# One bias table for each attention step, another bank for the second dense group, and transposes between dense groups

## The chip, the cores and the metric

The kernel runs on the 8 cores of one Trainium2 chip, one launch, the same program on each core. A time is device microseconds of the slowest core. Before the change the median of 3 runs is 994.11 us (994.08, 994.11 and 1022.89).

## The reference, cut to what matters

One layer: sliding-window attention, residual and layer norm, then a dense product with a mixture of low-rank experts, residual and layer norm.

```python
# x: [8192, 2048] f32 as given; H = 32 heads of D = 64, window 512
q, k, v = x @ Wq, x @ Wk, x @ Wv
scores = q_blocks @ k_of_previous_and_own_block.T * 64**-0.5 + bias   # bias[h, distance]
scores = where(0 <= distance < 512 (and, in block 0, own block only), scores, -1e30)
m = max(scores.max(-1), sink)
p = exp(scores - m);  denom = p.sum(-1) + exp(sink - m)
x1 = layernorm(x + (p @ v / denom) @ Wo)
logits = x1 @ router_w.T          # 8 experts, the best 2, weights normalised
Ax = x1 @ lora_A                  # 8 experts of rank 16
x2 = layernorm(x1 + x1 @ weight.T + (Ax * w) @ lora_B * 2)
```

The bias is the same function of the distance for every query, so its table for a head can be read from one row with a shift of one element for each of 128 partitions. x is one sequence of 8192 tokens, of which each core has 1024 of its own, two blocks of queries, and 512 halo tokens ahead of them. On core 0 there is nothing ahead: a flag, 0 or there a very large number, is added to the bias wherever a key lies in the halo.

## The kernel before, in words

All products are in bf16. `Plan.put` appends each instruction to the queue of its engine (T TensorE, V VectorE, S ScalarE, G GpSimd, Y SyncE) with the semaphores it waits for; each queue runs strictly in the order in which the program was written. DMAs are issued from G and Y, with rings of 16 and 12 semaphores: the issue that takes a semaphore again waits for the DMA that had it.

**Dense groups.** A group is 16 matmuls of 512 columns (K `k_group` L359 to 370, Q `q_group` L372 to 385, the output projection `wo_group` L558) or 32 of 256 (V `v_group` L387) into one bank of PSUM. `Feed` holds them in a queue, and the attention takes two of them for each double-step.

**Attention.** 16 pairs of heads, each with 2 blocks of queries (n) and 4 chunks of 128 queries (c): 128 steps, done two at a time, so 64 double-steps, four for each pair (n0c0, n0c2, n1c0, n1c2). Seven banks are used in turn: bank 0 (psP), banks 1 to 3 (psS, head 0 of the pair, "hh 0") and 4 to 6 (psS, hh 1). Scores of the two steps of a double-step fill banks 1 to 6: step u lies in banks 1 and 4, step u+1 in 2, 3 and 5, 6. One double-step is:

1. PE: scores, 8 matmuls (L430 and on).
2. DVE: `bias_min`, score plus bias with its running minimum, in the order (u, hh 0), (u, hh 1), (u+1, hh 0), (u+1, hh 1). For n = 1 that is one instruction over 640 columns (L458). For n = 0 it is two, one over the (4-c)*128 columns of the halo with a table that has the flag in it (L450), and one over the rest (L458), which starts from the minimum of the first. Each writes its result with a second short instruction (the "x1" reads of an accumulator).
3. ACT: exponent (L483) of each, with the sum of its row.
4. DVE: `normalise`, reciprocal (L491) and two multiplications (L495), for step u and then for step u+1. For hh 1 in pairs 1 to 14 the normalised block is transposed by a DMA from the queue SP (L501).
5. PE: one dense group into bank 0, then one into **bank 6**, which comes free with the last of the four reductions. Within the second one the blocks that go by PE are transposed (`transpose` L507, five 128x128), after shares of the group's columns (0.45, then 0.35; with four turns in pairs 0 and 15 0.2, 0.25, 0.25, 0.2).
6. `unload` copies the transposed block out of the one bank psT: hh 1 on DVE (L521), hh 0 on ACT (L523). Bank psT is also that of the next step's target, `pv`.
7. `pv` (L533) after the last chunk of a block, 16 matmuls into that same bank, one or two double-steps late; its result is copied to SBUF on DVE (L542).

`load_bias` issues on SP, a pair ahead, a 320 KB table for each head and a 256 KB one with the flag in it, both from a row in DRAM (`gscr`) that was made at the start.

**Pair 15** has no K or Q of a next pair to do and takes output projections for its dense groups. Their weights (L197, called from `load_wo`) are 16 DMAs of 128x512 for each of four column blocks; those for blocks 1 and 2 are put on POOL's queue at the end of pair 14 and wait for K and V groups of pair 15 to give their buffers back. The residual rows `xr` (L725) follow on the same queue; the addition behind a group of the output projection (`add_chunk` L572) needs those of its tokens, and only then is the group's bank free again.

**Dense part.** Output projections of tokens 512 to 1023, the layer norm (`ln_scales` L583: aggregate, add epsilon L587, logarithm, exponential), transposes of the normalised rows (`y_transpose` L613, two halves of eight 128x128, unloaded on ACT L617), the router (`router` L627: 16 matmuls of 136 columns, then a chain of ten small operations on DVE, L636 to 651, with one exponential on ACT, L644), the transpose of the chosen expert rows (`scx_transpose` L656, unloaded on ACT L660), and the last product, 32 groups of 16 matmuls (`ffn_main` L666) closed by one low-rank matmul (`ffn_low` L673, which needs the scx transpose of its tokens). The last norm is `norm2`, L682 to 692.

## Time and profile before

| | |
|---|---|
| median of the runs | 994.11 us |
| the profiled execution: its own time | 993.41 us |
| its span (core 4; the others 988.3 to 991.3) | 991.2 us |
| granted TensorE clock, mean by core | 0.975 to 0.979 |
| PE busy | 857.7 us, 87% |
| DVE busy | 515.7 us, 52% |
| ACT busy | 438.4 us, 44% |
| POOL busy | 140.7 us, 14% |

Stages of core 4 (each with its length, the time that PE was busy in it, the granted clock and the mean share of the DMA engines):

| stage | us | PE busy | clock | DMA |
|---|---|---|---|---|
| 0 to 65, loading | 65 | 32.76 | 0.89 | 0.99 |
| 65 to 150, pairs 0 and 1 | 85 | 72.85 | 0.98 | 0.79 |
| 150 to 683, pairs 2 to 14 | 533 | 469.85 | 1.00 | 0.76 |
| 683 to 746, pair 15 | 63 | 47.30 | 0.89 | 0.84 |
| 746 to 837, output projection | 91 | 90.53 | 1.00 | 0.79 |
| 837 to 914, routers, first half of the last product | 77 | 67.48 | 0.96 | 0.01 |
| 914 to 991.2, rest | 77.2 | 66.21 | 0.95 | 0.35 |

A table of this kind says where PE, the busiest engine, stands still. Which wait that is, is read from the waits of PE and then from the timelines.

### The profile page before, as it was taken

The page shows a single profiled execution, that of the slowest core. Times are in us where ns is not written, and L with a number is a line of the kernel's source. Part 1 is how long each engine was busy: PE and PEld are TensorE (multiplying, and loading weights), DVE is VectorE, ACT ScalarE, POOL GpSimd, SP SyncE. Part 2 cuts the span into 40 slices and gives each one's busy share as a digit, 9 for nine tenths or more (in the row PEclk, how much of TensorE's full clock was granted, in tenths as well). Part 3 has the DMA queues.
Part 4 walks back from the last instruction along what each step waited for, and adds up shares of the span by engine and source line. Part 5 has one row for each costly group of instructions (what it writes and reads, how often), then busy time and mean ns, then how long its engine had stood idle before and what let it go on. Part 6 is the DMA issues. An engine that isn't in the chain of part 4 may idle for free.

```text
span 991.2 us, 18052 instructions; the slowest of 8 cores (988.3 to 991.3 us)
## 1 busy us (share of the span) xinstructions
PE 857.7 (87%) x5880; PEld 483.4 (49%) x5880; DVE 515.7 (52%) x1509; ACT 438.4 (44%) x882; POOL 140.7 (14%) x269
## 2 busy tenths in 40 slices
PE   4478898898988989889898998989779999888995
PEld 2244464555546556455554654645334455444442
DVE  2025555656456564655646555465645635535643
ACT  2125465656656565565655565565420242221000
POOL 5101304301030030120102001003600000000000
PEclk9889899999999999999999999999979999999998
DMA  8999787995993988869589397465967587000522
GB/s 127 159 157 128 76 112 93 167 140 68 96 143 52 124 92 110 101 83 135 64 98 148 51 117 122 80 118 77 201 90 161 138 136 120 0 2 24 149 83 85
DMA packets 125515, 104.72 MB, mean 106 GB/s; under 512 B 81072, under 2 KB 110768, under 8 KB 123888
## 3 DMA queue, kind: packets, MB, share of 16 engines
q0 software_dynamic: 37728, 53.53, 39.4%
q1 hardware_dynamic: 87696, 50.04, 32.3%
q8 instruction: 49, 0.80, 0.4%
q14 instruction: 42, 0.34, 0.1%
HBM read 125.91 MB, written 8.59 MB: 136 GB/s over the span
## 4 chain that ended last, share of the span: by engine, by line
PE 58%; ACT 12%; DVE 10%; issue 10%; DMA 6%; POOL 2%; DVEq 0%; ACTq 0%; POOLq 0%
PE psS L666 10%; ACT sb L483 9%; PE psS L553 9%; PE psS L375 8%; PE psS L393 8%; DVE sb L458 7%; PE psS L362 5%; DMA sb<-xt 5%; PE psS L430 4%; PE psT L507 4%; PE psT L533 4%; DVE sb L450 3%; ACT sb L523 2%; POOL sb L197 2%; DMA sb<-xr 2%
## 5 line engine op out<-in xcount | busy, mean ns | idle before, releaser
L483 ACT ACTIVATE sb<-sb 128x641 bf16<-128x641 f32 x256 | 213.5, 834 | 162.5 <-DVE sb L458 150.4
L458 DVE CUSTOM_DVE_ANT_0 sb<-psS,sb 128x640 f32<-128x640 f32 (+4 forms) x256 | 180.0, 716 | 73.5 <-PE psS L430 43.3
L523 ACT ACTIVATE sb<-psT 128x640 bf16<-128x640 bf16 x128 | 90.0, 703 | 92.6 <-PE psT L507 92.6
L362 PE MATMUL psP<-sb 128*128 128x512 bf16 x496 | 114.9, 384 | 15.2 <-DMA sb<-xt 15.2
L450 DVE CUSTOM_DVE_ANT_0 sb<-psS,sb 128x512 f32<-128x512 f32 (+3 forms) x128 | 70.2, 548 | 81.4 <-PE psS L430 80.4
L375 PE MATMUL psS<-sb 128*128 128x512 bf16 x368 | 87.7, 379 | 27.4 <-DVE sb L491 27.4
L666 PE MATMUL psS<-sb 128*128 128x512 bf16 x448 | 104.1, 388 | 0.0
L362 PE MATMUL psS<-sb 128*128 128x512 bf16 x272 | 71.1, 397 | 30.7 <-DVE sb L491 17.7
L495 DVE TENSOR_SCALAR sb<-sb 128x640 bf16<-128x640 bf16 x256 | 87.9, 385 | 18.7 <-DVE sb L491 6.4
L553 PE MATMUL psS<-sb 128*128 128x512 bf16 x417 | 95.6, 385 | 2.4 <-DVE sb L491 2.4
L393 PE MATMUL psS<-sb 128*128 128x256 bf16 x736 | 90.9, 272 | 6.3 <-DVE sb L491 4.9
L393 PE MATMUL psP<-sb 128*128 128x256 bf16 x736 | 84.4, 273 | 0.0
L542 DVE CAST sb<-psT 128x512 bf16<-128x512 f32 x32 | 22.1, 690 | 119.1 <-PE psT L533 119.1
L362 PEld LDWEIGHTS psP<-sb 128*128 128x128 bf16 x496 | 46.2, 98 | 75.2 <-issue 25.6
L574 DVE TENSOR_TENSOR sb<-psS,sb 128x512 f32<-128x512 f32 x57 | 39.2, 687 | 83.7 <-PE psS L673 44.7
L393 PEld LDWEIGHTS psS<-sb 128*128 128x128 bf16 x736 | 68.6, 98 | 20.7 <-issue 13.8
L507 PE MATMUL psT<-sb 128*128 128x128 bf16 x720 | 64.9, 222 | 13.3 <-DVE sb L521 6.8
L393 PEld LDWEIGHTS psP<-sb 128*128 128x128 bf16 x736 | 70.1, 98 | 12.3 <-issue 4.4
L507 PEld LDWEIGHTS psT<-sb 128*128 128x128 bf16 x720 | 51.4, 99 | 39.8 <-issue 20.9
L666 PEld LDWEIGHTS psS<-sb 128*128 128x128 bf16 x448 | 44.2, 100 | 53.1 <-issue 4.5
L375 PEld LDWEIGHTS psS<-sb 128*128 128x128 bf16 x368 | 33.2, 97 | 69.5 <-issue 38.1
L197 POOL DMA_DIRECT2D sb<-wk x58 | 31.1, 553 | 253.5 <-PE psP L362 252.5
(113 smaller groups left out, 834.3 us busy)
## 6 DMA issues: line engine op xcount, KB each, us to landing
sb<-gscr SPq DMA_DIRECT2D x32, 320.0 KB, 11.8
...
```

Source lines behind the costliest of these rows:

```text
L197: return put("G", lambda g: g.dma_start(out=b(dst, [1, width]), in_=bass.AP(src, row0 * cols + c0, [[cols, 128], [1, width]])), after=afte ...
L362: tok = put("T", lambda t, i=i: t.matmul(bank_ap(bank, [1, 512]), b(WK[pr % 2] + i * 128, [1, 128]), b(XT[blk] + i * 512, [1, 512]), start ...
L375: tok = put("T", lambda t, i=i: t.matmul(bank_ap(bank, [1, 512]), b(WQ[pr % 2] + i * 128, [1, 128]), b(XT[blk + 1] + i * 512, [1, 512]), s ...
L393: tok = put("T", lambda t, i=i, half=half, blk=blk, part=part: t.matmul(p(tens, off + 256 * half, [1, 256]), b(XT[blk] + i * 512 + part * ...
L450: first = put("V", lambda v, init=init: v.tensor_tensor_reduce(out=f(sx, [1, halo]), in0=p(psS[hh], base, [1, halo]), in1=f(HB[pr % 2][hh] ...
L458: tok = put("V", lambda v: v.tensor_tensor_reduce(out=f(sx + 2 * halo, [1, 640 - halo]), in0=p(psS[hh], base + halo, [1, 640 - halo]), in1 ...
L483: e_tok[u, hh] = put("S", lambda s: s.activation(b(pslot(u, hh), [1, 641]), f(SX[hh], [1, 641]), ACT.Exp, bias=f(st + 4 * hh + 2, [1, 1]), ...
L495: norm_tok[u, hh] = put("V", lambda v, hh=hh, pb=pb: v.tensor_scalar_mul(b(pb, [1, 640]), b(pb, [1, 640]), f(st + 12 + 2 * hh, [1, 1])), a ...
L507: tr_tok[u, hh] = put("T", lambda t, k=k: t.transpose(p(psT, k * 128, [1, 128]), b(pslot(u, hh) + k * 128, [1, 128]), b(IDB, [1, 128])), a ...
L523: tok = put("S", lambda s: s.activation(dst, src, ACT.Copy), after=after, mark=True)
L553: return put("T", lambda e: e.matmul(bank_ap(bank, [1, 512]), b(AT + i * 1024 + t * 128, [1, 128]), b(WO[oc] + i * 512, [1, 512]), start=f ...
L666: put("T", lambda e, i=i: e.matmul(bank_ap(bank, [1, 512]), b(AT + i * 1024 + t * 128, [1, 128]), b(WT[oc] + i * 512, [1, 512]), start=(i ...
```

## The change

1. **One table for each step.** The flagged tables are no longer loaded. POOL makes them from the plain ones (`new_tables`, `next_tables`), one for each parity of c and each head, 640 columns: flag added on the halo part, plain copy of the rest. `bias_min` is then one instruction of 640 columns in every step. The second half of `gscr` and its loads go.
2. **Unloads and result copy.** All unloads of transposed blocks are on DVE; the copy of a block's result after `pv` is on ACT.
3. **normalise(u+1)** stands behind the unload of the first step's last block, just ahead of the transposes of (u+1, hh 0).
4. **Second group in bank 3** in place of 6. Bank 3 comes free with the third reduction.
5. **Shares** 0.3 and 0.35 in place of 0.45 and 0.35.
6. POOL's ring of semaphores has 32 in place of 16; `load_wo` issues DMAs of 128x2048 (block 0 still 128x512), and blocks 1 and 2 stand in pair 15's first double-step, after the tables. One buffer for probabilities fewer for hh 1 (6).
7. **Dense part.** Each scx transpose stands behind a group of the last product, as does each half of a y transpose; routers come two groups later; the last group is two halves of 256 columns; epsilon is the bias operand of the logarithm; the last norm is split in three, 832 columns on ACT, 640 and 576 on DVE.

```diff
-PBN = (2, 7)
+PBN = (2, 6)
...
+    def halo_table(pr, c, c0, c1, flagged, after):
+        for hh in range(2):
+            src = f(BI[pr % 2][hh] + 2 * c0, [1, c1 - c0])
+            dst = f(TB[c % 2][hh] + 2 * c0, [1, c1 - c0])
+            if flagged:
+                tok = put("G", lambda g, dst=dst, src=src: g.tensor_scalar(
+                    dst, src, flg, None, ALU.add), after=after + [bias_tok[pr, hh], t_fl],
+                    mark=True)
+            else:
+                tok = put("G", lambda g, dst=dst, src=src: g.tensor_copy(dst, src),
+                          after=after + [bias_tok[pr, hh]], mark=True)
+            halo_tok[pr, hh, c] = tok
+
+    def new_tables(pr):
+        for c in range(2):
+            used = [ttr_tok.get((8 * pr - 6 + c, hh)) for hh in range(2)]
+            halo_table(pr, c, 0, 512 - 128 * c, True, used)
+            halo_table(pr, c, 512 - 128 * c, 640, False, used)
+
+    def next_tables(pr):
+        for c in (2, 3):
+            used = [ttr_tok[8 * pr + c - 2, hh] for hh in range(2)]
+            halo_table(pr, c, 512 - 128 * c, 768 - 128 * c, False, used)
...
     def bias_min(u, hh):
         pr, n, c = steps[u]
-        halo = (4 - c) * 128 if n == 0 else 0
...
+        table = BI[pr % 2][hh] if n else TB[c % 2][hh]
+        ready = bias_tok[pr, hh] if n else halo_tok[pr, hh, c]
         tok = put("V", lambda v: v.tensor_tensor_reduce(
...
+            out=f(SX[hh], [1, 640]), in0=p(psS[hh], T1 if c % 2 else T0, [1, 640]),
+            in1=f(table, [1, 640]), scale=1.0, scalar=f(NSK + 2 * h, [1, 1]),
...
-        if hh == 1:
-            tok = put("V", lambda v: v.tensor_copy(dst, src), after=after, mark=True)
-        else:
-            tok = put("S", lambda s: s.activation(dst, src, ACT.Copy), after=after, mark=True)
+        tok = put("V", lambda v: v.tensor_copy(dst, src), after=after, mark=True)
...
-        at_tok[pr, n] = psT_free[0] = put("V", lambda v: v.tensor_copy(
-            b(AT + pr * 1024 + n * 512, [1, 512]), p(psV, 0, [1, 512])),
+        at_tok[pr, n] = psT_free[0] = put("S", lambda s: s.activation(
+            b(AT + pr * 1024 + n * 512, [1, 512]), p(psV, 0, [1, 512]), ACT.Copy),
...
         normalise(u)
-        normalise(u + 1)
...
-        feed.begin(6)
+        feed.begin(3)
         turns = [(w, hh) for w in (u, u + 1) for hh in range(2) if not by_dma(w, hh)]
-        share = {2: (0.45, 0.35, 0.2), 4: (0.2, 0.25, 0.25, 0.2, 0.1)}[len(turns)]
+        share = {2: (0.3, 0.35), 4: (0.2, 0.25, 0.25, 0.2)}[len(turns)]
...
+        if n == 0 and c == 0:
+            next_tables(pr)
+            if pr == 15:
+                load_wo(1, [wk_done[15], wv_done[7]])
+                load_wo(2, [wq_done[15], wv_done[7]])
+        if n == 1 and c == 0 and pr + 1 < NPAIR:
+            new_tables(pr + 1)
         for w, hh in turns:
+            if w == u + 1 and hh == 0:
+                normalise(w)
...
-        if n == 1 and c == 2 and pr == 14:
-            load_wo(1, [wk_done[15], wv_done[7]])
-            load_wo(2, [wq_done[15], wv_done[7]])
...
         held.append((t, 0) + ffn_main(t, 0))
-    for t in range(4):
         scx_transpose(t)
...
-            if idx in (1, 3, 5, 7):
-                y_transpose(4 + idx // 2, 0)
-                y_transpose(4 + idx // 2, 1)
-            if idx in (2, 4, 6, 8):
-                router(3 + idx // 2)
-            if idx in (5, 7, 9, 11):
-                scx_transpose(4 + (idx - 5) // 2)
+            if idx <= 8:
+                y_transpose(4 + (idx - 1) // 2, (idx - 1) % 2)
+            if idx in (3, 5, 7, 9):
+                router(4 + (idx - 3) // 2)
+            if idx > 8:
+                scx_transpose(idx - 5)
...
+    ends = [ffn_main(7, 3, part) for part in ((0, 256), (256, 512))]
+    ffn_low(7, 3, *ends[0], part=(0, 256), slot=3)
+    ffn_low(7, 3, *ends[1], part=(256, 512), slot=4)
```

How the queues change, at three places. In the rows, sb is SBUF, psP, psS and psT are banks of PSUM, and "ISA" is the reduction, with the read of its result (128x1) behind it.

VectorE, second double-step of a pair's first block of queries (n0c2): the reductions of step u+1, then the normalising. Before:

```order
L450 ISA sb<-psS,sb 128x384
L450 ISA sb 128x1
L458 ISA sb<-psS,sb 128x256
L458 ISA sb 128x1
...
L491 RECIPROCAL sb<-sb 128x2
L495 TENSOR_SCALAR sb<-sb 128x640 x2
L491 RECIPROCAL sb<-sb 128x2
L495 TENSOR_SCALAR sb<-sb 128x640 x2
```

Now:

```order
L467 ISA sb<-psS,sb 128x640
L467 ISA sb 128x1
L467 ISA sb<-psS,sb 128x640
L467 ISA sb 128x1
L497 RECIPROCAL sb<-sb 128x2
L501 TENSOR_SCALAR sb<-sb 128x640 x2
L526 COPY sb<-psT 128x640
L497 RECIPROCAL sb<-sb 128x2
L501 TENSOR_SCALAR sb<-sb 128x640 x2
L526 COPY sb<-psT 128x640
```

One reduction stands for two, and the copy out of psT (L526), which was on ACT, stands between the two normalisings.

TensorE, one double-step: the group in bank 0, the second group with the two transposed blocks, the next scores. Before (psS0 holds banks 1 to 3, psS1 banks 4 to 6):

```order
L362 MATMUL psP<-sb 128x512 x16
L375 MATMUL psS1<-sb 128x512 x8
L507 MATMUL psT<-sb 128x128 x5
L375 MATMUL psS1<-sb 128x512 x8
L507 MATMUL psT<-sb 128x128 x5
L430 MATMUL psS0<-sb 128x384
```

Now:

```order
L384 MATMUL psP<-sb 128x512 x16
L397 MATMUL psS0<-sb 128x512 x5
L513 MATMUL psT<-sb 128x128 x5
L397 MATMUL psS0<-sb 128x512 x11
L513 MATMUL psT<-sb 128x128 x5
L452 MATMUL psS0<-sb 128x384
```

The second group is in the other head's banks, and its first five matmuls, not eight, stand ahead of the first transposes. Where `pv` follows in the same double-step (rows not shown), five matmuls of 512 columns or ten of 256 now stand between the last transposes and it; before it was two or five.

GpSimd, end of pair 14 and pair 15. Before (xr residual rows, wo output weights, wt weights of the last product):

```order
L725 DMA sb<-xr 128x2048
L197 DMA sb<-wo 128x512 x32
L725 DMA sb<-xr 128x2048 x2
L197 DMA sb<-wo 128x512 x16
L197 DMA sb<-wt 128x8192
```

Now:

```order
L733 DMA sb<-xr 128x2048
L337 TENSOR_SCALAR sb<-sb 128x512 x2
L341 COPY sb<-sb 128x128 x2
L337 TENSOR_SCALAR sb<-sb 128x384 x2
L341 COPY sb<-sb 128x256 x6
L198 DMA sb<-wo 128x2048 x8
L733 DMA sb<-xr 128x2048 x2
L198 DMA sb<-wo 128x2048 x4
L198 DMA sb<-wt 128x8192
```

The tables of pair 15 stand ahead of the output weights, of which there are 8 issues for 32. Four of the six copies of 256 columns are those of `next_tables`, which wait for the reductions of pair 15's first two steps.

## Rows read from the trace of the kernel before

**Rows 1.** Waits of PE, whole run: waited for: us, times, longest.
```profile
PE psS L375 <- DVE sb L491: 27.2, 22, 1.6
PE psS L362 <- DVE sb L491: 19.3, 14, 1.5
...
PE psT L533 <- ACT sb L523: 12.8, 28, 0.5
...
PE psT L613 <- ACT sb L617: 5.1, 4, 1.3
PE psS L393 <- DVE sb L491: 4.9, 9, 1.5
...
PE psT L656 <- ACT sb L617: 2.5, 2, 1.3
...
PE psT L656 <- ACT sb L660: 1.6, 3, 0.5
```

**Rows 2.** Timeline of PE, 416 to 425: start, us, what [idle before <-releaser].
```profile
417.52 0.72 PE L430 MATMUL psS<-sb 64*128 64x384 bf16 x8
...
422.25 1.89 PE L375 MATMUL psS<-sb 128*128 128x512 bf16 x8 [0.45 <-DVE sb L491]
```

**Rows 3.** Timeline of DVE, same stretch.
```profile
418.31 0.87 DVE L458 CUSTOM_DVE_ANT_0 sb<-psS,sb 128x640 f32<-128x640 f32 x1
...
421.16 0.08 DVE L458 DVE_READ_ACCUMULATOR2_ANT sb<- 128x1 f32 x1
...
422.02 0.09 DVE L458 DVE_READ_ACCUMULATOR2_ANT sb<- 128x1 f32 x1
...
422.29 0.68 DVE L495 TENSOR_SCALAR sb<-sb 128x640 bf16<-128x640 bf16 x2
```

**Rows 4.** Groups of instructions: busy us, mean ns | idle before, what ended it.
```profile
L375 PE MATMUL psS<-sb 128*128 128x512 bf16 x368 | 87.7, 379 | 27.3 <-DVE sb L491 27.2
...
L521 DVE COPY sb<-psT 128x640 bf16<-128x640 bf16 x16 | 7.8, 490 | 17.4 <-PE psT L507 17.4
```

**Rows 5.** DMA issues: count, KB each, median us from issue to landing.
```profile
sb<-gscr SPq DMA_DIRECT2D x32, 320.0 KB, 11.1
...
sb<-sb SPq DMA_TRANSPOSE x112, 5.0
```

**Rows 6.** Groups of instructions on POOL, columns as in rows 4.
```profile
L197 POOL DMA_DIRECT2D sb<-wq x58 | 30.8, 548 | 50.1 <-PE psT L507 44.5 <-issue 2.6 <-PE psS L375 2.1
...
L250 POOL IOTA sb<- 32x768 f32 x1 | 0.8, 761 | 0.0
```

**Rows 7.** Timeline of POOL, pair 15.
```profile
681.92 2.64 POOL L197 DMA_DIRECT2D sb<-wo  x5 [28.72 <-PE psS L393]
...
702.23 0.53 POOL L725 DMA_DIRECT2D sb<-xr  x1 [0.62 <-DMA sb<-wo]
```

**Rows 8.** Chain of waits, pair 15: start, us, what.
```profile
702.23 15.12 DMA sb<-xr
```

**Rows 9.** Timeline of PE, pair 15.
```profile
683.80 3.40 PE L362 MATMUL psP<-sb 128*128 128x512 bf16 x15 [0.16 <-issue]
...
745.76 1.28 PE L533 MATMUL psT<-sb 128*64 128x512 bf16 x16
```

**Rows 10.** Timeline of PE, dense part.
```profile
841.32 13.76 PE L666 MATMUL psS<-sb 128*128 128x512 bf16 x62
```

**Rows 11.** Timeline of DVE, dense part.
```profile
845.91 0.29 DVE L651 TENSOR_TENSOR sb<-psS,sb 128x128 bf16<-128x128 f32 x1
```

**Rows 12.** Timeline of ACT, dense part.
```profile
852.54 0.30 ACT L644 ACTIVATE sb<-sb 128x8 f32<-128x8 f32 x1 [2.31 <-DVE sb L641]
```

**Rows 13.** Windows: length, PE, PEld, DVE, ACT, POOL busy (x), PEclk, DMA, GB/s.
```profile
887.40:890.80 3.40, 3.40 (x9) 1.18 (x8) 0.00 (x0) 0.00 (x0) 0.00 (x0) 0.50 0.02 5
901.10:904.40 3.30, 3.30 (x10) 1.11 (x8) 0.00 (x0) 0.28 (x1) 0.00 (x0) 0.50 0.01 2
```

**Rows 14.** Last activation of the run, columns as in rows 4.
```profile
L692 ACT ACTIVATE sb<-sb 128x1024 f32<-128x1024 f32 x1 | 1.2, 1242 | 0.4 <-DVE sb L687 0.4
```

More of the change, by code:

```diff
@@ L24 @@
 GW = 768
[L25 removed]
+PBN = (2, 6)
 T0, T1 = 128, 768
 ENGINE_SEM = {"T": "sT", "V": "sV", "S": "sS", "G": "sG"}
[L29 removed]
+DMA_RING = {"Y": [f"dY{i}" for i in range(12)], "G": [f"dG{i}" for i in range(32)]}
 ALL_SEMS = list(ENGINE_SEM.values()) + DMA_RING["Y"] + DMA_RING["G"]
@@ L154, in build_program @@
     BI = [[take(2 * 640) for _ in range(2)] for _ in range(2)]
-    HB = [[take(2 * 512) for _ in range(2)] for _ in range(2)]
+    TB = [[take(2 * 640) for _ in range(2)] for _ in range(2)]
     SX = [take(2 * 642) for _ in range(2)]
@@ L158, in build_program @@
     IDB = take(128)
+    CID = take(2 * 8)
     NSK = take(2 * 32)
     STA = [take(2 * 8) for _ in range(4)]
-    LNS = [take(2 * 32) for _ in range(8)]
+    LNS = [take(2 * 40) for _ in range(8)]
     DGP = SX[1]
@@ L232, in build_program @@
                 dma=True)
-    t_cid = put("Y", lambda y: y.dma_start(out=f(DGP + 16, [1, 4], rows=32), in_=cid_in.ap()),
+    t_cid = put("Y", lambda y: y.dma_start(out=f(CID, [1, 4]), in_=cid_in.ap()),
                 dma=True)
@@ L248, in build_program @@
         base=0, channel_multiplier=1), after=[t_i0], mark=True)
-    DST, TA, TB, GG, GH = [SETUP + 2 * GW * k for k in range(5)]
+    DST, TA, TU, GG = [SETUP + 2 * GW * k for k in range(4)]
     t_dst = put("G", lambda g: g.iota(f(DST, [1, GW], rows=32), [[-1, GW]], base=639,
@@ L570, in build_program, with add_chunk @@
     left = [4] * 8
-    def add_chunk(t, oc, k, bank, tok, which, whole=True):
-        rc = R1[t] + oc * 1024
+    def add_chunk(t, oc, k, bank, tok, which, whole=True, part=(0, 512), slot=None):
+        c0, c1 = part
+        rc = R1[t] + oc * 1024 + 2 * c0
         r = release(k, put("V", lambda v: v.tensor_tensor(
-            f(rc, [1, 512]), bank_ap(bank, [1, 512]), f(rc, [1, 512]), ALU.add),
+            f(rc, [1, c1 - c0]), bank_ap(bank, [1, c1 - c0]), f(rc, [1, c1 - c0]), ALU.add),
             after=[tok, r_tok[t]], mark=True))
@@ L727, in load_r, with load_wo @@
             in_=bass.AP(xr_in, t * 128 * DM, [[DM, 128], [1, DM]])), after=after, dma=True)
-    def load_wo(oc, after=()):
-        wo_tok[oc] = [load_cast(WO[oc] + 512 * j, wo_in, oc * 128, NI * 512, 512, after=after,
-                                c0=512 * j) for j in range(16)]
+    def load_wo(oc, after=(), width=2048):
+        wo_tok[oc] = []
+        for j in range(0, 8192, width):
+            wo_tok[oc] += [load_cast(WO[oc] + j, wo_in, oc * 128, NI * 512, width, after=after,
+                                     c0=j)] * (width // 512)
     def in_turn(*gens):
```

134 lines of the change are left out of this document (58 added, 76 removed).

## The prediction

> **What bounds the kernel now.** I read the table of stages first. PE is busy 857.7 of 991.2 us, and most of its idle time, 63 us, lies in pairs 2 to 14, at full clock and with the DMA engines not full. That stretch is 13 times the same 41 us, so whatever waits there is paid again and again. The waits of PE [rows 1] say what it is: the rows that end at the reciprocal L491 (27.2 + 19.3 + 4.9 us, 45 times) all stand ahead of the second dense group. L491 is only the last DVE instruction in time; what holds the group is its bank, number 6, which comes free with the fourth reduction. The second kind of wait is that of `pv` for the unload on ACT, 12.8 us in 28 places, about one for each block of queries.
>
> The timelines of one double-step show the bank's wait in place. Scores start at 417.52 and the second group at 422.25, after 0.45 us of idle time [rows 2]: PE was ready 4.28 us after the scores began. The third reduction reads out at 421.16 + 0.08 = 421.24, 3.72 after the scores began [rows 3]. So bank 3 would have been free 0.56 us before PE wanted it. Bank 6 came free at 422.02 + 0.09 = 422.11, and the group started 0.14 after that, which I take as the price of a semaphore. This is a double-step of n = 1, with one reduction for each block. With n = 0 the pair of instructions is longer and the waits reach 1.6 us (the "longest" of rows 1). One table makes the n = 0 chain the same as this one.
>
> **The sum, step by step** (against the profiled execution's 993.4 us, 0.7 below the median).
>
> *Second group, parts 1, 3, 4.* The three rows make 27.2 + 19.3 + 4.9 = 51.4 us; 1.6 of it is one wait in pair 15, which I leave to that term. The other 49.8 go: bank 3 is free at 3.72, PE arrives at 4.28. A wait costs a little more than its row says. Matmuls of 512 columns show a mean of 379 ns each [rows 4], but eight take 1.89 us together [rows 2], (1.89 - 0.38) / 7 = 0.216 apart; the first after a wait has no neighbour to overlap with, so each wait hides 0.379 - 0.216 = 0.16 us more.
>
> *`pv`, parts 2 and 5.* Unload on DVE takes 0.49 [rows 4]; five matmuls ahead of `pv` cover 5 x 0.216 = 1.08 us, and two semaphores with the unload want 0.14 + 0.49 + 0.14. The 12.8 us go too. For 45 + 28 waits the hidden 0.16 make 11.7. Together -(49.8 + 12.8 + 11.7) = **-74.3**.
>
> *What is late next.* With those waits gone PE comes earlier to the first transposes, behind five matmuls instead of eight: 4.28 + 5 x 0.216 = 5.36 after the scores began. The block to be transposed is ready with the first multiplication, half of the 0.68 at 422.29 [rows 3]: 422.29 + 0.385 + 0.14 for the semaphore - 417.52 = 5.30. That is nearly level, and every delay on DVE now shows. I allow 0.7 us in n0c0 (two sink copies more on ACT, tables on POOL beside it), 0.2 in n0c2, 0.1 in n1c0 and 0.2 in n1c2, 1.2 for each pair, x 15 = **+18**. Bounds: half of it and 2.0 for each pair, +9 and +30.
>
> *What is hidden.* normalise(u+1) moves behind the first unload; its own transposes follow a group's share later, but the DMA transposes of (u+1, hh 1) are also issued later, and SP has `load_bias`'s two issues ahead of them in n0c0. They land 5.0 us after issue [rows 5], and `pv` for them is two double-steps away. The result copy moves to ACT, which loses 128 unloads and was idle more than half of the time before. The 32 loads of 256 KB go; nothing waited for them, so nothing is counted.
>
> *POOL, part 1.* Each pair adds 12 instructions with 2 x (512 + 384 + 128 + 256) + 4 x 256 = 3584 columns. The trace has one row of POOL that computes over columns, an IOTA of 768 in 761 ns [rows 6], 1.0 ns each; with 0.15 for each instruction 5.4 us a pair. Its DMA issues, some 12 a pair at 548 ns [rows 6], are 6.6 more, in a pair of 41 - (74.3 - 18) / 15 = 37.3 us. The buffers of `next_tables` come free with the first double-step's four reductions, by 422.11 - 417.52 = 4.6 us after its scores; four copies of 0.41 end at 6.3, and the next scores stand some 9 to 10 after these, so 3 us are left. `new_tables`, 2560 columns in 3.8 us, has two double-steps, some 18 us, and the plain table it reads, 11.1 us from issue to landing [rows 5], was issued two double-steps before it. Hidden at this rate; the bound is among the rivals. DMA issues queued behind `next_tables` wait at most until those 6.3, and weights are loaded a pair or more ahead.
>
> *Pair 15, part 6.* The first output weights were issued at 681.92, and the residual rows on the same queue at 702.23, landing 15.12 later [rows 7, 8], 35.4 us after the first. PE's last attention work, `pv` at 745.76, followed 28.4 after that landing [rows 9]. Now the first issue waits for the K group that starts the pair (683.80 + 16 x 0.216 = 687.3 [rows 9]) and four table copies of 0.41 behind it, so 688.6, with the same bytes ahead of the rows: 688.6 - 681.92 = **+7**. Bounds: 0, since 8 issues for 32 can only help, and +14, twice that, if 128x2048 DMAs share their engines worse.
>
> *Dense part, part 7.* The waits for unloads on ACT (5.1 + 2.5 + 1.6 us [rows 1], 9 times) go, with the hidden 0.16 each: -10.6. Two stretches of 3.4 us ran at a granted clock of 0.50, 1.2 GHz, though PE was busy throughout them [rows 13]: at full clock they would take half. If they follow the bunches of transposes and routers ahead of them, both end: -3.4; I keep one, +1.7. New: scx(0) stood behind four groups (62 recorded matmuls, 13.76 us from 841.32 [rows 10]) and now behind one, at 841.32 + 16 x 0.216 = 844.77, while its rows are ready at 845.91 + 0.29 + 0.14 [rows 11]: 1.6 us. scx(1) waits for the copy of scx(0), which on ACT stands behind the fourth router's exponential, 852.54 + 0.30 [rows 12], then takes 0.28 itself (the one of ACT in the second window of [rows 13]); with a semaphore 853.2 against PE at 844.77 + 1.6 + 3.45 = 849.8: 3.4. The scx of token block 4 in the same way about 1.2. Sum of the new waits +6.2. The tail: halves of 256, 832 columns for 1024 of the 1242 ns activation [rows 14] and no epsilon step, -0.8 (0 to -1.2). Together -10.6 - 3.4 + 1.7 + 6.2 - 0.8 = **-6.9**.
>
> Total -74.3 + 18 + 7 - 6.9 = -56.2: 993.4 - 56.2 = 937.2, and **938** as the median.
>
> **Rivals.**
>
> *A. The wait moves to the transposes* (0.20). POOL, which hardly computed before, now works beside DVE's copies and multiplications. Rows of before show no such overlap, so its price is open: 0 below, and above it one POOL instruction (0.5 us at 1 ns for 512 columns) for each double-step, since the chain to the first transposes is level. 0.5 x 60 = +30: 968. If two meet each time, +60: 998. I give 0.13 to faster and 0.07 to within 2%. The Trainium skill's page "SBUF — State Buffer", section "Who interferes with whom", speaks for it: a copy or tensor_scalar of DVE in a two-port mode and a GpSimd instruction exclude each other for the whole instruction. No row of before shows it; by that rule the sum lies between 938 and 968.
>
> *B. POOL cannot make the tables in time* (0.05), the case on the slower side. Its budget is 37.3 - 6.6 - 2 us for 3584 columns, 8 ns each; beyond that the reductions of n = 0 wait for tables and PE for them. At 10 ns it costs (10 - 8) x 3.584 = 7.1 a pair, x 15: 938 + 107 = 1045; 1014, 2% slower, is passed at about 9.4 ns. Against it: the nearest row, 1.0 ns. 
>
> *C. Pair 15 costs more* (0.08). The rows that the additions wait for come later than computed, banks stay taken, and PE stops, its clock falling as in the 0.89 of that stage: +20 in place of +7, 951.
>
> *D. Nothing is given back* (0.11). The transposes are met in time throughout and scx waits hide: 938 - 18 + 5, about 925.
>
> My forecast, 925 to 955, has the remaining 0.56. The range takes in D and most of A: **920 to 964**. A measurement here tells 2% from no change, so faster is below 974.2 and slower above 1014.0: faster 0.56 + 0.08 + 0.11 + 0.13 = **0.88**, same **0.07**, slower **0.05**.
>
> **What would show it.** In the waits of PE of the changed kernel the rows for the second group should be near nothing, `pv`'s too, and new ones for the transposes behind the multiplication, some 18 us, most of them in n0c0. DVE's n = 0 reductions are all about 0.87 us [rows 3]. If POOL's copies take well over 1 ns for each column or DVE's multiplications over 0.5 us beside them, A or B is at work. In pair 15 an additions' wait for the residual rows decides C. In the dense part scx(0) and scx(1) should show 1.6 and 3.4 us. What would make me wrong most: that bank 3 is not free in time, because the third reduction is behind something new on DVE.

## The result, and the profile after

The changed kernel takes 937.50 and 936.46 us in its undisturbed runs (its median, 946.68, has two disturbed ones in it); the ratio to before is 0.9432, 95% interval 0.9403 to 0.9461. The forecast was 938. The profiled execution took 937.5 us, span 935.9 on core 3 (the others 928.2 to 934.8), clocks 0.971 to 0.977; PE is busy 852.4 us of it, 91%.

Stages, from the first scores of a pair, the last `pv`, the first router and the last matmul in the timelines of PE: the two profiled cores (4 before, 3 after), and the difference between the medians of all eight cores.

| stage | before | after | difference | median core | forecast |
|---|---|---|---|---|---|
| start to the first scores | 64.98 | 58.00 | -7.0 | -6.3 | 0 |
| pairs 0 and 1 | 84.84 | 82.17 | -2.7 | -4.5 | -7.5 |
| pairs 2 to 14 | 533.10 | 486.75 | -46.4 | -47.0 | -48.8 |
| pair 15 to the end of `pv` | 64.12 | 72.51 | +8.4 | +5.6 | +7 |
| output projection | 90.28 | 90.28 | 0 | 0 | 0 |
| routers to the last matmul | 143.20 | 137.21 | -6.0 | -6.0 | -6.1 |
| last matmul to the end | 10.79 | 9.01 | -1.8 | +0.2 | -0.8 |

Core 4's span before is 991.3 us; the busy times and the 991.2 in "Time and profile before" are core 5's. In the forecast column the 15 pairs share the sum of the second group, `pv` and what is given back evenly.

The first row was forecast as nothing, and it is the change's. The loads of x compete with whatever else is loaded before the first scores, when the DMA engines are full (a share of 0.99 in the stage before). The kernel before puts the first 256 KB tables there, and so does the run with two reductions below. DMA issues: count, KB each, median us from issue to landing; first two rows of that run, then the changed kernel.

```profile
sb<-gscr SPq DMA_DIRECT2D x32, 256.0 KB, 13.6
sb<-xt POOLq DMA_DIRECT2D x12, 512.0 KB, 45.7
```

```profile
sb<-xt POOLq DMA_DIRECT2D x12, 512.0 KB, 39.7
```

x lands in 44.3 us in the kernel before. On all 24 cores of the three profiles that load the flagged tables (before, before with bank 3, two reductions) the first scores start at 64.2 to 66.6 us, on all 88 of the other eleven at 56.3 to 62.0, the run without any flagged tables among them.

The waits of PE after the change (who waits, for what: us, times, longest), to be read against [rows 1]:

```profile
PE psT L513 <- DVE sb L501: 17.2, 30, 1.3
PE psT L513 <- DVE sb L526: 16.4, 5, 11.1
...
PE psT L660 <- ACT sb L664: 4.0, 3, 2.8
PE psT L536 <- DVE sb L526: 2.2, 3, 0.9
...
PE psT L660 <- DVE sb L642: 1.4, 1, 1.4
```

No row for the second dense group is left, and `pv` (now L536) waits 2.2 us for 12.8. New are the transposes (L513) behind the multiplication, 17.2 us in 30 places, and behind the copy L526, 16.4 in 5, of which 14.9 in pair 15. Of the 17.2 us, 7.5 lie in n0c0 and 1.0 in n1c0 of pairs 2 to 14, and 8.4 in pairs 0 and 15, where four blocks of a double-step go by PE. The waits in the dense part are those for the scx transposes.

Double-steps n0c0 and n1c0 of pair 9, on PE, DVE, GpSimd and, for n0c0 alone, ACT (start, us, instruction, [idle before]):

```profile
408.06 0.44 PE L513 MATMUL psT<-sb 128*128 128x128 bf16 x5 [0.54 <-DVE sb L501]
...
426.64 0.44 PE L513 MATMUL psT<-sb 128*128 128x128 bf16 x5 [0.20 <-DVE sb L501]
```

```profile
406.20 0.88 DVE L467 CUSTOM_DVE_ANT_0 sb<-psS,sb 128x640 f32<-128x640 f32 x1 [0.27 <-ACT sb L489]
...
407.27 0.96 DVE L501 TENSOR_SCALAR sb<-sb 128x640 bf16<-128x640 bf16 x2
...
425.83 1.18 DVE L501 TENSOR_SCALAR sb<-sb 128x640 bf16<-128x640 bf16 x2
```

```profile
407.22 0.83 POOL L341 COPY sb<-sb 128x256 f32<-128x256 f32 x2 [1.72 <-DVE sb L497]
...
424.98 2.52 POOL L337 TENSOR_SCALAR sb<-sb 128x384 f32<-128x384 f32 x2
```

```profile
403.97 0.84 ACT L489 ACTIVATE sb<-sb 128x641 bf16<-128x641 f32 x1 [0.93 <-DVE sb L467]
...
404.80 0.19 ACT L486 ACTIVATE sb<-sb 128x1 f32<-128x1 f32 x1
405.13 0.83 ACT L489 ACTIVATE sb<-sb 128x641 bf16<-128x641 f32 x1
```

The two multiplications of a step took 0.68 us before [rows 3]. Beside GpSimd's copies from 407.22 they take 0.96, beside its additions of the flag from 424.98 1.18, and the transposes that wait for the first of the two start 0.54 and 0.20 late. In n0c0 a copy of the sinks (L486) stands between the first two exponents, which start 1.16 us apart (0.86 in n1c0, 422.83 and 423.69); the fourth reduction waits 0.27 us for the second of them and starts 3.27 us after the first reduction, for 2.91 in n1c0. The groups of instructions say the same over the whole run (busy us, mean ns | idle before):

```profile
L467 DVE CUSTOM_DVE_ANT_0 sb<-psS,sb 128x640 f32<-128x640 f32 x256 | 219.7, 883 | 144.8 <-PE psS L452 113.9 <-ACT sb L489 22.2 <-ACT sb L486 6.6
...
L526 DVE COPY sb<-psT 128x640 bf16<-128x640 bf16 x144 | 70.7, 491 | 92.9 <-PE psT L513 92.9
...
L501 DVE TENSOR_SCALAR sb<-sb 128x640 bf16<-128x640 bf16 x256 | 97.9, 423 | 13.8
...
L337 POOL TENSOR_SCALAR sb<-sb 128x512 f32<-128x512 f32 x32 | 50.1, 1570 | 91.2 <-DMA sb<-gscr 81.2 <-DVE sb L526 5.9 <-DVE sb L497 3.6
...
L337 POOL TENSOR_SCALAR sb<-sb 128x384 f32<-128x384 f32 x32 | 39.9, 1256 | 0.0
...
L341 POOL COPY sb<-sb 128x256 f32<-128x256 f32 x96 | 37.5, 419 | 266.3 <-DVE sb L467 238.8 <-DVE sb L497 27.5
...
L341 POOL COPY sb<-sb 128x128 f32<-128x128 f32 x32 | 8.6, 293 | 0.0
```

The multiplication's mean is 423 ns; the reduction, with one operand in PSUM (883), and the copy out of PSUM (491) have no such loss, as the run without tables shows below. GpSimd needs 50.1 + 39.9 + 37.5 + 8.6 = 136 us for the tables, 8.5 for each pair, 2.4 ns for each column where I took 1.0.

Pair 15: the queue of GpSimd, the transfer in the chain of waits, and PE.

```profile
631.99 0.83 POOL L341 COPY sb<-sb 128x256 f32<-128x256 f32 x2 [1.72 <-DVE sb L497]
632.77 4.34 POOL L198 DMA_DIRECT2D sb<-wo  x8
637.07 1.17 POOL L733 DMA_DIRECT2D sb<-xr  x2
```

```profile
637.07 29.14 DMA sb<-xr
```

```profile
667.53 0.69 PE L513 MATMUL psT<-sb 128*128 128x128 bf16 x5 [11.12 <-DVE sb L526]
```

The output weights go out 5.9 us (632.77) after the pair's scores (626.92), and the residual rows behind 4 MB of them land 29.14 us after their issue, 39.3 after the scores. Before it was 717.35 - 682.92 = 34.4 [rows 7, 8]. PE stands 11.12 us and, later in the pair, 3.03 more. The dense part, its scx transposes and the group behind them:

```profile
798.49 0.22 PE L660 MATMUL psT<-sb 128*128 128x128 bf16 x1 [1.39 <-DVE sb L642]
...
804.95 0.22 PE L660 MATMUL psT<-sb 128*128 128x128 bf16 x1 [2.79 <-ACT sb L664]
805.00 5.30 PE L671 MATMUL psS<-sb 128*128 128x512 bf16 x16
```

Windows of the whole of pair 15 and of that group (us, busy time of PE, PEld, DVE, ACT, POOL, granted clock, DMA share, GB/s):

```profile
626.92:699.43 72.51, 51.48 (x307) 24.30 (x304) 36.44 (x86) 17.43 (x39) 9.05 (x18) 0.81 0.62 116
805.00:810.30 5.30, 5.30 (x19) 2.16 (x20) 0.86 (x5) 0.28 (x1) 0.00 (x0) 0.68 0.01 3
```

Pair 15 ran at a mean clock of 0.81 (0.89 before, core 4), the group at 0.68. Over the cores pair 15 takes 67.9 to 72.5 us, for 63.6 to 65.2 before.

### The profile page after: what moved, and what is told of

The parts are those of the page before. It is cut to its first block, busy times and chain, and to the rows that moved or that the text cites. A ratio compares the mean times of both kernels' runs of the same rounds, so it can differ in the third digit from the quotient of the medians.

```text
span 935.9 us, 17958 instructions; the slowest of 8 cores (928.2 to 935.9 us)
## 1 busy us (share of the span) xinstructions
PE 852.4 (91%) x5897; PEld 479.3 (51%) x5897; DVE 533.2 (57%) x1336; ACT 370.9 (40%) x786; POOL 257.4 (27%) x425
## 4 chain that ended last, share of the span: by engine, by line
PE 69%; DMA 8%; DVE 8%; ACT 7%; issue 7%; POOL 1%; DVEq 0%; ACTq 0%; POOLq 0%
PE psS L671 9%; PE psS L556 8%; PE psP L415 8%; PE psS L415 8%; PE psS L397 6%; PE psT L513 5%; ACT sb L489 5%; PE psS L384 5%; PE psS L452 5%; DMA sb<-xt 5%; PE psP L384 4%; PE psT L536 4%; DMA sb<-xr 3%; DVE sb L467 3%; PE psP L397 2%
## 5 line engine op out<-in xcount | busy, mean ns | idle before, releaser
L467 DVE CUSTOM_DVE_ANT_0 sb<-psS,sb 128x640 f32<-128x640 f32 x256 | 219.7, 883 | 144.8 <-PE psS L452 113.9
L526 DVE COPY sb<-psT 128x640 bf16<-128x640 bf16 x144 | 70.7, 491 | 92.9 <-PE psT L513 92.9
L341 POOL COPY sb<-sb 128x256 f32<-128x256 f32 (+1 forms) x128 | 46.0, 387 | 266.3 <-DVE sb L467 238.8
L337 POOL TENSOR_SCALAR sb<-sb 128x512 f32<-128x512 f32 (+1 forms) x64 | 90.0, 1413 | 91.2 <-DMA sb<-gscr 81.2
L501 DVE TENSOR_SCALAR sb<-sb 128x640 bf16<-128x640 bf16 x256 | 97.9, 423 | 13.8
L671 PE MATMUL psS<-sb 128*128 128x512 bf16 (+1 forms) x464 | 102.9, 376 | 0.0
L513 PE MATMUL psT<-sb 128*128 128x128 bf16 x720 | 65.3, 222 | 36.6 <-DVE sb L501 17.2
L556 PE MATMUL psS<-sb 128*128 128x512 bf16 x417 | 97.6, 391 | 0.1
L397 PE MATMUL psS<-sb 128*128 128x512 bf16 x368 | 87.7, 379 | 0.0
L513 PEld LDWEIGHTS psT<-sb 128*128 128x128 bf16 x720 | 47.5, 99 | 77.6 <-issue 69.4
L384 PEld LDWEIGHTS psP<-sb 128*128 128x128 bf16 x496 | 46.4, 99 | 75.6 <-issue 26.5
L578 DVE TENSOR_TENSOR sb<-psS,sb 128x512 f32<-128x512 f32 (+1 forms) x58 | 39.3, 678 | 76.9 <-PE psS L679 38.7
L384 PE MATMUL psS<-sb 128*128 128x512 bf16 x272 | 69.2, 388 | 9.9 <-DMA sb<-xt 8.4
L415 PEld LDWEIGHTS psS<-sb 128*128 128x128 bf16 x736 | 70.3, 98 | 9.1
L671 PEld LDWEIGHTS psS<-sb 128*128 128x128 bf16 x464 | 45.2, 99 | 49.5 <-issue 2.3
L556 PEld LDWEIGHTS psS<-sb 128*128 128x128 bf16 x417 | 41.1, 100 | 48.6 <-issue 5.0
L452 PE MATMUL psS<-sb 64*128 64x384 bf16 (+1 forms) x512 | 52.2, 304 | 3.8 <-ACT sb L486 0.8
```

What stands on the lines that cost most here:

```text
L337: tok = put("G", lambda g, dst=dst, src=src: g.tensor_scalar(dst, src, flg, None, ALU.add), after=after + [bias_tok[pr, hh], t_fl], mark=True)
L384: tok = put("T", lambda t, i=i: t.matmul(bank_ap(bank, [1, 512]), b(WK[pr % 2] + i * 128, [1, 128]), b(XT[blk] + i * 512, [1, 512]), start ...
L397: tok = put("T", lambda t, i=i: t.matmul(bank_ap(bank, [1, 512]), b(WQ[pr % 2] + i * 128, [1, 128]), b(XT[blk + 1] + i * 512, [1, 512]), s ...
L415: tok = put("T", lambda t, i=i, half=half, blk=blk, part=part: t.matmul(p(tens, off + 256 * half, [1, 256]), b(XT[blk] + i * 512 + part * ...
L452: tok = put("T", lambda t, hh=hh, base=base, c0=c0, w=w, tile=tile: t.matmul(p(psS[hh], base + c0, [1, w]), b(QT[pr % 2] + tile * 128, [1, ...
L467: tok = put("V", lambda v: v.tensor_tensor_reduce(out=f(SX[hh], [1, 640]), in0=p(psS[hh], T1 if c % 2 else T0, [1, 640]), in1=f(table, [1, ...
```

## The experiments

Each kernel is the changed one with one edit, unless it says otherwise. A difference by the ratios is taken of 994 us; by the times alone it can come out 2 or 3 us smaller or larger. As a common measure I use the mean distance from one double-step's scores to the next one's on PE, pairs 3 to 14:

| kernel | n0c0 | n0c2 | n1c0 | n1c2 | pair | ratio to before, interval |
|---|---|---|---|---|---|---|
| before | 10.00 | 11.67 | 8.85 | 10.49 | 41.01 | 1 |
| changed | 8.94 | 9.93 | 8.62 | 9.94 | 37.44 | 0.9432 [0.9403, 0.9461] |
| before, bank 3 | 8.84 | 10.94 | 8.28 | 10.23 | 38.29 | 0.9593 [0.9578, 0.9609] |
| bank 6 | 9.21 | 10.28 | 9.13 | 10.16 | 38.78 | 0.9588 [0.9567, 0.9609] |
| two reductions | 9.65 | 10.79 | 8.37 | 9.94 | 38.75 | 0.9668 [0.9653, 0.9683] |
| no tables | 8.86 | 9.89 | 8.40 | 9.95 | 37.10 | 0.9358 [0.9342, 0.9375] |
| normalise(u) earlier | 8.25 | 10.22 | 8.33 | 9.99 | 36.80 | 0.9354 [0.9337, 0.9371] |
| unload on ACT | 8.94 | 9.76 | 8.56 | 9.77 | 37.03 | 0.9371 [0.9354, 0.9388] |
| normalise(u+1) back | 8.95 | 9.95 | 8.57 | 9.86 | 37.33 | 936.4 to 936.6 us |
| shares 0.45, 0.25 | 8.30 | 10.34 | 8.24 | 10.38 | 37.25 | 934.4 to 935.8 us |

**What the bank is worth.** The one edit on the kernel before, and its opposite on the changed one:

```diff
-        feed.begin(6)
+        feed.begin(3)
```

> The kernel before with one edit, the second dense group in bank 3. Theory (the fourth reduction held the group): n = 1 waits no more; n0c0 and n0c2 wait about 0.4 and 0.3 for the third pair of reductions (read out 4.51 us after the scores where PE comes at 4.28) and as much again at the transposes: -57 + 15 = -42, 952 us. The waits of pv (12.8 us) stay. Rival (bank 3 is of use only with the single reduction): only the waits of n = 1 go, about -15, 979 us.

955.4 us, -40 of the -57. Its waits of PE:

```profile
PE psT L533 <- ACT sb L523: 11.9, 26, 0.5
...
PE psS L375 <- DVE sb L458: 5.7, 15, 0.4
PE psT L507 <- DVE sb L495: 5.3, 7, 0.9
```

The 51.4 us of [rows 1] behind the reciprocal are down to 5.7 behind the third reduction, 0.4 each as computed; the 12 us of `pv` stay. Theory held, rival not.

> The changed kernel with its second dense group in bank 6 again. Theory (the bank holds the group): in the changed kernel's trace the fourth reduction is read out 0.14 us for the semaphore included at 407.23, 416.1, 425.8 and 434.3 in one pair, and the second group started at 406.27, 415.44, 425.19 and 434.38. So it would wait 0.96 + 0.65 + 0.6 + 0 = 2.2 us a pair, with the hidden 0.16 three times 2.7; the transposes behind it then no longer wait (0.54 + 0.20). Net about +2 us x 15 = +29: 966 us, and rows for the second group near 33 us in the waits of PE. Rival (the first transposed block is what PE waits for in any case, so that the wait only changes its place): within 5 us of the changed kernel, 937 to 942.

955.0 us, +18 (+15.5 by the ratios), between the two; a pair is 1.34 us longer, not 2. The waits are the theory's, smaller by a third:

```profile
PE psS L397 <- DVE sb L497: 14.5, 20, 1.2
...
PE psT L513 <- DVE sb L501: 6.6, 10, 1.3
...
PE psS L415 <- DVE sb L497: 3.9, 9, 0.7
PE psS L384 <- DVE sb L497: 3.3, 14, 0.5
```

21.7 us for the bank where 33 were expected, and 6.6 for 17.2 at the transposes: about half of what PE waits for the bank it would otherwise wait at the transposes.

**What the single reduction is worth.** Back to two, with the loaded flagged table:

```diff
-            in1=f(table, [1, 640]), scale=1.0, scalar=f(NSK + 2 * h, [1, 1]),
...
+        if halo:
+            first = put("V", lambda v, init=init: v.tensor_tensor_reduce(
+                out=f(sx, [1, halo]), in0=p(psS[hh], base, [1, halo]),
+                in1=f(TB[pr % 2][hh], [1, halo]), scale=1.0, scalar=init,
...
+            in1=f(BI[pr % 2][hh] + 2 * halo, [1, 640 - halo]), scale=1.0, scalar=init,
```

> The changed kernel with the two reductions and the loaded flagged table of before in the first block of queries. Theory (the single reduction is worth what it takes off the chain up to the first transposed block): before, in n0c2, normalising ended 6.45 us after the scores began, where PE comes at 5.36; so 1.1 us of wait in n0c2 and about 1.5 in n0c0 for the 0.54 of now, less 0.2 in n1c0 where GpSimd no longer disturbs: +1.9 us a pair x 15 = +28, 965 us. Rival (GpSimd's disturbance takes back most of what the single reduction gives): +5 us or less, at most 942.

962.6 us, +25. The transposes wait 28.0 us, 43 times, and the mean multiplication is 384 ns. n0c0 and n0c2 lose 0.71 and 0.86, n1c0 gains 0.25: 1.3 us a pair and not 1.9, about 20 us for the attention. That the total comes so near to the theory is chance, since this edit also brings back the loads of the flagged tables: the first scores start 7.5 us later (65.75 for 58.25, medians of the cores). The rival, 5 us or less, is out either way.

The run also shows what the parts beside the table and the bank are worth in the attention. It has the same reductions and the same bank as the kernel before with bank 3, and the other edits on top, yet its pair is longer, 38.75 for 38.29. The table and the bank pay; the new order on DVE, the engines of the copies and the new shares together do not, as long as there are two reductions.

**What GpSimd costs beside DVE.**

```diff
-        table = BI[pr % 2][hh] if n else TB[c % 2][hh]
+        table = BI[pr % 2][hh]
...
-            next_tables(pr)
...
-        if n == 1 and c == 0 and pr + 1 < NPAIR:
-            new_tables(pr + 1)
```

> The changed kernel without its tables on GpSimd: the first block of queries takes the plain table, so the flag of core 0 is left out. Theory (GpSimd's tables slow DVE's multiplications, which the transposes wait for): the two multiplications beside a table instruction took 0.96 and 1.18 us for 0.68; without tables their mean goes from 423 to 385 ns, the wait of the transposes from 17.2 us to about 10 (n0c0 0.54 to 0.26, n1c0 0.20 to 0), 930 us. Rival (the wait comes from the chain of reductions and the sink copies on ACT alone): waits 17 us, 937 us.

932.2 us, ratio 0.9358: 7 us less by the ratios, 5 by the times. Pairs 2 to 14 take 4.6 us less (4.0 on the median core). Groups of instructions, and a wait of PE:

```profile
L500 DVE TENSOR_SCALAR sb<-sb 128x640 bf16<-128x640 bf16 x256 | 87.7, 384 | 13.8
```

```profile
PE psT L512 <- DVE sb L500: 14.3, 26, 1.3
```

The multiplication is back at 384 ns, and the reduction and the copy out of PSUM take 883 and 491 as with the tables. n1c0 loses its 0.22. But the wait in n0c0 stays (8.86): 14.3 us of 17.2 are not GpSimd's, where the theory had left 10. Both were partly right: the interference is real and its price is 5 to 7 us; of what remains, the next run moves the part in n0c0.

**The order on DVE.**

```diff
+                if (w, hh) == (u + 1, 1):
+                    normalise(u)
                 bias_min(w, hh)
                 exponent(w, hh)
-        normalise(u)
```

> The changed kernel with normalise(u) ahead of the fourth reduction in place of behind it. Theory (what is left to wait for at the transposes is the fourth reduction's place on DVE ahead of normalise(u)): in n0c0 the third reduction ended at 405.92 and the second exponent at 406.06, so the first block could be ready at about 407.0, where PE comes at 407.5; in the other double-steps there is more room. The 17.2 us of waits go to about 3 (those of pair 15), with the hidden 0.16 each: about -18 us, 919 us. Rival (the fourth reduction is then late and with it the second step's block, so the wait moves to the second transposes): less than 5 us gained, 932 us or more.

930.5 us, ratio 0.9354, 8 us less, between theory and rival. n0c0 and n1c0 gain 0.69 and 0.29, all that PE waited there; n0c2 loses 0.29, 5.2 us of new waits at the second transposes in pairs 2 to 14. Two causes show. In four of these 13 pairs, as here in pair 9, GpSimd's additions slow multiplications ahead of the second transposes to 1.0 to 1.8 us, and the transposes wait 0.59 to 0.99 (PE, DVE, GpSimd):

```profile
415.80 0.44 PE L513 MATMUL psT<-sb 128*128 128x128 bf16 x5 [0.78 <-DVE sb L501]
```

```profile
415.03 1.51 DVE L501 TENSOR_SCALAR sb<-sb 128x640 bf16<-128x640 bf16 x2
```

```profile
414.73 3.23 POOL L337 TENSOR_SCALAR sb<-sb 128x512 f32<-128x512 f32 x2
```

normalise(u+1), now later, meets the flag additions: 1.51 us for 0.68, and the second transposes wait 0.78. These four pairs make 3.3 of the 5.2 us. In the other nine the transposes wait 0.15 to 0.38, in six of them with second multiplications of 0.71 us or less. There the rival is right: in pair 8 the reciprocal waits for the fourth exponent (PE, DVE):

```profile
378.77 0.44 PE L513 MATMUL psT<-sb 128*128 128x128 bf16 x5 [0.32 <-DVE sb L501]
```

```profile
377.97 0.17 DVE L497 RECIPROCAL sb<-sb 128x2 f32<-128x2 f32 x1 [0.22 <-ACT sb L489]
378.24 0.68 DVE L501 TENSOR_SCALAR sb<-sb 128x640 bf16<-128x640 bf16 x2
```

**The unload's engine.**

```diff
-        tok = put("V", lambda v: v.tensor_copy(dst, src), after=after, mark=True)
+        if hh == 1:
+            tok = put("V", lambda v: v.tensor_copy(dst, src), after=after, mark=True)
+        else:
+            tok = put("S", lambda s: s.activation(dst, src, ACT.Copy), after=after, mark=True)
```

> The changed kernel with the unload of hh 0 on ACT again (703 ns before, for 490 on DVE). Theory (the waits of pv went because five matmuls of 1.08 us now stand ahead of it, not because the unload is on DVE): two semaphores and the unload take 0.14 + 0.70 + 0.14 = 0.98 us, so pv waits hardly at all, and the time is 937 to 940. Rival (the unload's engine is what counts, ACT being behind with exponents): pv and the second transposes wait, 0.3 us in 30 to 60 places, 947 to 955 us.

932.9 us, ratio 0.9371: better than the changed kernel by 6 (5 by the times), which neither expected. `pv` does not wait for ACT, so the theory's reason holds: five matmuls cover either unload. The gain is in n0c2 and n1c2, 0.17 each; pair 0, where both heads go by PE, loses 1.5 us. The second transposes of n0c2, in the changed kernel and with this edit:

```profile
416.95 1.46 PE L384 MATMUL psS<-sb 128*128 128x512 bf16 x6
418.42 0.44 PE L513 MATMUL psT<-sb 128*128 128x128 bf16 x5
```

```profile
417.76 1.46 PE L384 MATMUL psS<-sb 128*128 128x512 bf16 x6
419.06 0.44 PE L513 MATMUL psT<-sb 128*128 128x128 bf16 x5
```

Six matmuls and then the transposes: 1.47 us after them in the one, 1.30 in the other. In the first, DVE's copy stands ahead of normalise(u+1), and the block is 0.17 late, which is too little for a row of the waits.

Can the order on DVE do the same, with normalise(u+1) back ahead of the copy?

```diff
         normalise(u)
+        normalise(u + 1)
...
-            if w == u + 1 and hh == 0:
-                normalise(w)
```

> The changed kernel with normalise(u+1) directly behind normalise(u) again, unloads still on DVE. Theory (with the copy out of psT on DVE ahead of normalise(u+1), the second block is ready at the earliest 1.75 us after the first transposes began, 0.17 us late in n0c2 and n1c2): both gaps go and the copies stand in DVE's idle time; the second transposes start 1.30 us behind the first group's end in place of 1.47. About 0.35 us a pair and 0.1 elsewhere, -6 us, 931 us. Rival (the copy behind normalise(u+1), which waits for the fourth exponent, comes late and the second transposes wait for psT): 937 to 942 us, with rows of PE that wait for L526.

936.4 to 936.6 us: the rival. The copy behind normalise(u+1) is late instead, and n0c2 keeps its length:

```profile
419.95 0.44 PE L513 MATMUL psT<-sb 128*128 128x128 bf16 x5 [0.23 <-DVE sb L526]
```

So with the copy on DVE either order costs about the same; of what was tried, only another engine for it helps.

The shares were the other way to give the first block time:

```diff
-        share = {2: (0.3, 0.35), 4: (0.2, 0.25, 0.25, 0.2)}[len(turns)]
+        share = {2: (0.45, 0.25), 4: (0.2, 0.25, 0.25, 0.2)}[len(turns)]
```

> The changed kernel with shares 0.45 and 0.25: 8, 4 and 4 matmuls for 5, 6 and 5. Theory (1.75 us from the first transposes to the second, by DVE's copy, reciprocal and multiplication): the first transposes wait no more (-17 us), but four matmuls put the second 1.14 us behind them, so 0.6 us of wait in each of 60 double-steps, +36: 955 us. Rival (there is room on DVE): only the first part, 920 us.

934.4 to 935.8 us, which is neither: n0c0 and n1c0 gain 0.64 and 0.38, n0c2 and n1c2 lose 0.41 and 0.44. The 1.75 us between the two blocks is there:

```profile
415.93 0.44 PE L513 MATMUL psT<-sb 128*128 128x128 bf16 x5
...
417.68 0.44 PE L513 MATMUL psT<-sb 128*128 128x128 bf16 x5 [0.45 <-DVE sb L501]
```

but the theory charged it to every double-step. In c = 0 the second block stands at the group's end, so only c = 2 pays.

**Pair 15 and the dense part.**

```diff
-            if pr == 15:
-                load_r(2, "G", [wv_done[7]])
...
+            if pr == 15:
+                load_r(2, "G", [wv_done[7]])
             next_tables(pr)
             if pr == 15:
                 load_wo(1, [wk_done[15], wv_done[7]])
```

> The changed kernel with the residual rows of token block 2 issued ahead of pair 15's tables and output weights. Theory (pair 15's stall, 11.1 + 3.0 us, is the residual rows queued behind 4 MB of weights): the rows land some 15 us after the pair's start, before any addition wants them; -14 us and about 2 from the clock that fell after the stall, 921 us. Rival (the output weights, now 1 MB later, are waited for in their place): -5 us or less, 932 us or more, with rows of PE that wait for the DMA of wo.

925.4 us, ratio 0.9300 [0.9285, 0.9315], 13 us less where 16 were expected. Pair 15 takes 58.3 us for 72.5 (628.17 to the end of `pv` at 685.22 + 1.28; the median core 58.3 for 69.5), at a mean clock of 0.91 for 0.81, and no wait for wo appears. The rows, issued at 627.66 and ahead of the weights, land 7.1 us later, where they took 29.14. Theory held, to 3 us.

```diff
         held.append((t, 0) + ffn_main(t, 0))
-        scx_transpose(t)
-    for h in held:
-        ffn_low(*h)
+        if t:
+            scx_transpose(t - 1)
+    ffn_low(*held[0])
+    ffn_low(*held[1])
+    scx_transpose(3)
+    ffn_low(*held[2])
+    ffn_low(*held[3])
```

> The changed kernel with each of the first four scx transposes one dense group later (the fourth behind two low-rank matmuls). Theory (they wait for the routers' small operations and for the copy behind the fourth router's exponential): 1.4 + 4.0 us of waits go, and the lower clock that followed (a group in 5.30 us for 3.6, once): -7 us, 930 us. Rival (the low-rank matmuls wait for the same copies in their place): within 2 us of the changed kernel, 935 to 939.

936.1 us, ratio 0.9401 [0.9381, 0.9421], which overlaps that of the changed kernel. In the trace the part from the first router to the end is 141.7 us (792.28 to 934.0) for 146.2, and the groups all take 3.6. To the last matmul it is 132.7 to 132.8 us on every core, for 135.5 to 137.2. One longer wait for ACT's copy remains:

```profile
807.52 0.22 PE L660 MATMUL psT<-sb 128*128 128x128 bf16 x1 [0.88 <-ACT sb L664]
```

The stage moved as the theory says, by 4.5 for 7; in the total it does not show, for pair 15 took 2.1 us more on the median core in this profile.

**Together.** Unload of hh 0 on ACT, normalise(u) ahead of the fourth reduction for c = 0 alone, and both edits of the section before:

> The changed kernel with four edits: hh 0 unloaded on ACT, normalise(u) ahead of the fourth reduction in n0c0 and n1c0 alone, residual rows of block 2 first in pair 15, the first four scx transposes a group later. Theory (four different waits): n0c0 -0.7 and n1c0 -0.3 us a pair, 14; unload on ACT 6; pair 15 12; scx 2; together -34, 903 us. Rival (the unload on ACT and the earlier normalise(u) take away the same delay on DVE): -20 to -25, 912 to 917 us.

908.77 and 908.84 us (before 993.07), without an interval: between theory and rival. A pair is 36.20, with n0c0 at 8.43 and not 8.25, and pair 0 takes 47.1 us for 43.2 (median cores). Then with DVE for the unloads of pairs 0 and 15:

> The kernel with the four edits, with the unload of hh 0 on ACT in pairs 1 to 14 alone, on DVE in pairs 0 and 15, where both heads are transposed by PE four times in a double-step. Theory (with four transposes close behind one another the longer unload on ACT, behind the exponents, is waited for): the transposes' waits were 10.2 us in pair 0 and 11.8 in pair 15 with ACT, 6.4 and 10.2 with DVE: -5 us, 904 us. Rival (in pairs 0 and 15 the reductions and exponents themselves are the chain): within 2 us, 907 to 910.

904.3 us, ratio 0.9084 [0.9071, 0.9098]: the theory, and faster than both kernels. Pair 0 is back at 42.6.

## Why the prediction was right

The mechanisms of the second group, `pv`, pair 15 and the scx transposes were right. That the total came within 1 us of 938 is in part luck: two terms missed by 5 to 6 us each, in opposite directions.

*Second group.* The wait was for the bank: one line on the kernel before takes most of it away, the opposite line brings 21.7 us back. The term -74.3 had the hidden 0.16 in it, and with +18 given back it made -3.75 a pair; in pairs 3 to 14 it was -3.57, in pair 1 -3.1 and in pair 0 -1.0 (median cores).

*What is late next.* This term was too small. Pairs 0 to 14 became 51.5 us shorter on the median core, so that of the 74.3 some 23 came back and not 18, within the bounds of 9 and 30. The causes found make about 1.2 us a pair. Of 8.94 in n0c0, 0.69 is the wait I had put at 0.7. It goes when normalise(u) stands ahead of the fourth reduction, and without GpSimd's tables most of it stays (6.0 of 7.5 us in pairs 2 to 14). The order alone does not make it, since n1c0 has the same order and waits 0.11 at most where GpSimd is not beside its multiplications. What n0c0 has more are the sink copies that I had named: they put the fourth reduction 0.36 later. No run takes them away, so their share is read from the trace and not shown by an experiment. The 0.2 for n0c2 and n1c2 I had on the first transposes; it is 0.17 on the second, from the copy on DVE. n1c0 has 0.2 in place of 0.1 and is GpSimd's. That the waits behind the multiplication sum to 17.2 us, near the 18 I named, is partly chance: 8.4 of them lie in pairs 0 and 15, and 7.5 in n0c0 of the others. In the working, half of 0.68 is 0.34; the 0.385 is the mean of one multiplication before (385 ns).

*What is hidden.* The loads of the flagged tables were put at nothing, because nothing waited for them. But they stood among the loads of x, for which PE waits at the start, and without them the first scores come 6.3 us earlier on the median core. The run with two reductions, which loads them again, gives it back (7.5 us).

*`pv`.* The step "parts 2 and 5" failed in one half: with hh 0's unload back on ACT the waits stay away, so part 5 takes them away, and that unload on DVE costs 5 to 6 us.

*GpSimd, and rival A.* 8.5 us a pair, not 5.4, is still hidden; B never came near (2.4 ns a column against 8). A is real in two of four double-steps, with a price of 5 to 7 us, not 30. In this case the multiplications from SBUF to SBUF go from 384 to 423 ns with the tables, and the reductions and the copies out of PSUM do not change (883 and 491 ns with and without). The rule in the Trainium skill's "SBUF — State Buffer", section "Who interferes with whom", has a DVE tensor_scalar in a two-port mode and a GpSimd instruction block each other. The trace agrees with it in kind; in which mode the multiplications ran, no row shows.

*Pair 15.* +8.4 for +7 on the profiled cores, +5.6 on the median one: the first weights went out 5.9 us after the scores (5.7 computed, though 687.3 and four copies of 0.41 make 688.9 and not 688.6) and the rows landed 4.9 later than before; 3.5 came after the landing, at a mean clock of 0.81 for that stage (0.89 before). That the rows' place in the queue is the lever, the run that issues them first shows; my C had the right mechanism for what was in the forecast already.

*Dense part.* scx(0) waited 1.39 (1.6 computed), scx(1) 2.79 (3.4), the later ones 1.2 (1.2), and one group ran at a granted clock of 0.68 in 5.30 us for 3.6. That is the 1.7 I had kept in size, but not in cause: I had tied it to the transposes and routers, and it stands right behind the wait of scx(1), without which all groups take 3.6 (the run with later scx transposes). From the first router to the last matmul this makes -6.0 for -6.1. The tail's -0.8 is not there: from the last matmul to the end it is 9.0 to 9.1 us on all cores, for 8.7 to 8.8 before on six cores and 10.7 to 10.8 on two, one of them the profiled one.
